# A banded-attention and expert block in which the route weights are spread by DMA through HBM, pair by pair, and the down product is one plain fp32 matmul

### What is the reference?

```python
q = (x @ Wq + bq).reshape(B, S, nh, hd)          # x is layer-normed; 16 heads of 8; k and v alike
scores = jnp.einsum('bqhd,bkhd->bhqk', q, k) / jnp.sqrt(hd)
scores = jnp.where(jnp.abs(idx[:, None] - idx[None, :]) <= 16, scores, -jnp.inf)
out = jnp.einsum('bhqk,bkhd->bqhd', softmax(scores), v).reshape(B, S, Hs) @ Wo + bo
x = x + layernorm(out)
scores = softmax(layernorm(x) @ classifier_weight.T)      # 40 experts, the last 8 are "zero" experts
_, topk_idx = top_k(scores + bias, 6)                     # w_full: 2.5 * score where chosen, else 0
out0 = h * w_full[:, 32:].sum(-1, keepdims=True)          # h = layernorm(x)
for Wgu, Wd, we in experts:                               # 32 routed experts, inner width 64
    gate, up = split(h @ Wgu.T, 2)
    out = out + we[:, None] * (silu(gate) * up @ Wd.T)
x = x + layernorm(out)
```

### What was edited?

The route weights are no longer spread by a TensorE product with a selector. They are written to HBM once for each sequence, and each pair's two rows are read back by two DMAs, each broadcasting one row to 64 partitions, into a ring of eight tiles, two pairs ahead. GpSimd multiplies by that tile (VectorE did, from PSUM); the high and low parts of the hidden tile are gone, and down is one plain fp32 product, five slots behind the gate instead of three. Up has two PSUM banks in turn. The second half of the expert weights is loaded on ScalarE's queue, in the first step's slot 0. The second norm goes from VectorE to ScalarE. For the last sequence the down products of the last four pairs and the final norm go by halves. Matmuls whose result is not read are put into the first two steps. The loop over the middle steps is written out, and the loads are issued slot by slot.

```diff
-    LAG = 3
+    GB, HB = 6, 4
+    LAG = 5
+    RING = 8
+    AHEAD = 2
+    AT_ONCE = 3
+    CLOCK_AT = {(-8, 0): (20, 0), (-5, 2): (6, 0), (0, 0): (8, 3), (1, 2): (8, 3), (2, 2): (8, 3), (3, 2): (8, 3)}
+    CLOCK_SECOND_AT = {(-8, 2): (6, 7), (-5, 2): (12, 11), (-3, 2): (3, 11)}
...
 # SyncE
+            def store_route(b):
+                sp.wait_ge(route_t_ready, b + 1)
+                for r in range(RING):
+                    at_least(sp, route_in[r], 32 * (PAIRS // RING) * b)
+                sp.dma_start(route_dram, route_t[:]).then_inc(route_out, 16)
+                sp.wait_ge(route_out, 16 * (b + 1))
+
+            def spread_route(e, p):
+                n = e * PAIRS + p
+                rows = route_dram.rearrange("(p e) t -> e p t", e=2)
+                at_least(sp, hidden_ready, n + 1 - RING)
+                for half in range(2):
+                    sp.dma_start(route_wide[INNER * half:INNER * (half + 1), n % RING, :],
+                                 rows[half, p:p + 1].partition_broadcast(INNER)).then_inc(route_in[n % RING], 16)
...
-            for half in range(2):
...
+            load_weights(sp, 0)
...
 # GpSimd
-            def hidden_low(e, p):
+            def weigh(e, p):
                 n = e * PAIRS + p
-                pool.wait_ge(h_hi_ready, n + 1)
+                pool.wait_ge(route_in[n % RING], 32 * (n // RING + 1))
+                pool.wait_ge(gated_ready, n + 1)
                 at_least(pool, down_done, n + 1 - HB)
-                pool.tensor_tensor(h_lo[:, p % HB, :], hidden[:, p % 2, :], h_hi[:, p % HB, :].bitcast(F32),
-                                   ALU.subtract).then_inc(h_lo_ready, 1)
+                pool.tensor_tensor(hidden[:, p % HB, :], gated[:, n % GB, :], route_wide[:, n % RING, :],
+                                   ALU.mult).then_inc(hidden_ready, 1)
...
 # ScalarE
+            def second_norm(b, a):
+                act.wait_ge(x1_rstd_ready, b + 1)
+                if a is not None:
+                    act.wait_ge(xn_turned, a + 1)
+                normalise(x2, lambda j: x1[:, j, :], a_rstd, x1_shift, x2_ready)
...
-            def hidden_high(e, p):
...
+                        if slot == 0:
+                            load_weights(act, 1)
...
 # VectorE
+                at_least(dve, hidden_ready, n + 1 - GB)
+                dve.tensor_tensor(gated[:, n % GB, :], silu_sb[:, p % 2, :], up_ps[p % 2][:],
+                                  ALU.mult).then_inc(gated_ready, 1)
...
-            def weigh(e, p):
...
 # TensorE
+            def keep_clock(count, turned_tiles=0):
...
+                for _ in range(count):
+                    pe.matmul(up_odd[:], ones_bf[:], bias_zero[:], start=True, stop=True, skip_group_check=True)
...
-            def spread_route(e, p):
...
             def expert_down(e, p):
                 n = e * PAIRS + p
-                pe.wait_ge(h_hi_ready, n + 1)
-                pe.wait_ge(h_lo_ready, n + 1)
+                if e == LAST:
+                    if p < PAIRS - HB:
...
+                        last_down(p, 0)
+                        last_down(p, 1).then_inc(down_done, 1)
+                    if p == PAIRS - 1:
+                        for q in range(PAIRS - HB, PAIRS):
+                            pe.wait_ge(hidden_ready, e * PAIRS + q + 1)
+                            last = last_down(q, 0)
+                        last.then_inc(y_half_done, 1)
+                        for q in range(PAIRS - HB, PAIRS):
+                            last_down(q, 1).then_inc(down_done, 1)
+                    return
+                pe.wait_ge(hidden_ready, n + 1)
...
-                three_products(y_ps[:], down_hi[:, p, :], down_lo[:, p, :], h_hi[:, p % HB, :], h_lo[:, p % HB, :],
-                               p == 0, p == PAIRS - 1).then_inc(down_done, 1)
+                pe.matmul(y_ps[:], down_t[:, p, :], hidden[:, p % HB, :], start=(p == 0),
+                          stop=(p == PAIRS - 1)).then_inc(down_done, 1)
```

More of the change, by code:

```diff
@@ L44, in shape_constants, with build_block @@
         band[:, b] = np.where(seen, 0.0, NEG)
[L45 to L53, removed]
+    return ident, band.reshape(P, nb * KW), own_head
+def build_block(nc, x, Wq, bq, Wk, bk, Wv, bv, Wo, bo, cls_w, cls_bias, w_gu, w_down, table, band, heads_table, out):
     NSEQ, S, _ = x.shape
@@ L109, in build_block @@
         gu_hi, gu_lo = (sb(n, [P, PAIRS, 2, P], F32R) for n in ("gu_hi", "gu_lo"))
-        down_hi, down_lo = (sb(n, [P, PAIRS, P], F32R) for n in ("down_hi", "down_lo"))
+        down_t = sb("down_t", [P, PAIRS, P])
         x_sb = sb("x_sb", [P, TILES, P])
@@ L156, in build_block @@
         top8 = sb("top8", [P, TILES, 8])
[L157 to L161, removed]
+        route_t = sb("route_t", [ROUTED, S])
+        route_wide = sb("route_wide", [P, RING, S])
+        route_dram = nc.dram_tensor("route_dram", [ROUTED, S], F32).ap()
+        pair_sb = sb("pair_sb", [P, 2 + GB + HB, S])
+        silu_sb, gated, hidden = pair_sb[:, 0:2], pair_sb[:, 2:2 + GB], pair_sb[:, 2 + GB:]
         y_t = k_f
@@ L235, in build_block @@
                      turn_x2=(-3, 0), logits=(-3, 1), values=(-1, 0), turn_route=(-1, 2),
[L236 to L239, removed]
+                     scores=((1, 1), (2, 2), (3, 2), (4, 2)), turn_y=(6, 0), mix_first=(7, 1))
@@ L258, in run_steps @@
             step(1, 0, None, 0)
-            with eng.Fori(2, NSEQ) as a:
+            for a in range(2, NSEQ):
                 step(a, a - 1, a - 2, a - 1)
@@ L262, in run_steps, with load_weights @@
             step(None, None, NSEQ - 1, None)
+        gu = w_gu[0:ROUTED].rearrange("(p e) (s i) h -> e i p s h", e=2, s=2)
+        down = w_down.rearrange("e h i -> h e i")
+        def load_weights(eng, half):
+            pairs = slice(HP * half, HP * (half + 1))
+            for e in range(2):
+                for s in range(2):
+                    eng.dma_start(gu_rows[half][INNER * e:INNER * (e + 1), :, s, :],
+                                 gu[e, :, pairs, s, :]).then_inc(gu_in[half], 16)
+            eng.dma_start(down_rows[half].rearrange("h p (e i) -> h (p e) i", e=2),
+                         down[:, 2 * HP * half:2 * HP * (half + 1), :]).then_inc(down_in[half], 16)
         block = ctx.enter_context(nc.Block())
@@ L298, in store, with store_last @@
                 sp.dma_start(out[bass.ds(e, 1)].rearrange("a (j p) h -> p (a j) h", p=P), res).then_inc(out_done, 16)
+            def store_last():
+                for half in range(2):
+                    sp.wait_ge(res_ready, LAST + HT * (half + 1))
+                    sp.dma_start(out[LAST, half * HT * P:(half + 1) * HT * P].rearrange("(j p) h -> p j h", p=P),
+                                 res[:, half * HT:(half + 1) * HT]).then_inc(out_done, 16)
             def keep(b):
@@ L307, in _ @@
             sp.dma_start(table_sb[:], table).then_inc(table_in, 16)
-            for dst, src in ((wq_sb, Wq), (wk_sb, Wk)):
+            for dst, src in ((wq_sb, Wq), (wk_sb, Wk), (own_head, heads_table)):
                 sp.dma_start(dst[:], src).then_inc(front_in, 16)
-            gu = w_gu[0:ROUTED].rearrange("(p e) (s i) h -> e i p s h", e=2, s=2)
-            down = w_down.rearrange("e h i -> h e i")
-            for half in range(2):
[L314 to L320, removed]
+            load_weights(sp, 0)
             for dst, src in ((wo_sb, Wo), (bv_sb, bv.rearrange("(p a) -> p a", a=1)), (cls_sb, cls_w),
@@ L325, in _, with step @@
             sp.wait_ge(dve_consts, DVE_SETS)
-            spread_values(0)
+            for c in range(4):
+                spread_values(0, c)
             load_x(1)
[L328 to L343, removed]
+            def step(a, b, late, early):
+                for slot in SLOTS:
+                    at = slot + AHEAD
+                    if at < 0 or at >= AT_ONCE:
+                        e, p = pair_of(at, late, early)
+                        if e is not None:
+                            spread_route(e, p)
+                    if early is not None and slot == 0:
+                        store_route(b)
+                        for p in range(AT_ONCE):
+                            spread_route(early, p)
+                    if a is not None and slot == SP_AT["parts"]:
+                        part_queries_keys(a)
+                    if a is not None and slot in SP_AT["values"]:
+                        spread_values(a, SP_AT["values"].index(slot))
+                    if b is not None and slot == SP_AT["x_again"]:
+                        load_x_again(b)
+                    if a is not None and a + 1 < NSEQ and slot == SP_AT["x"]:
+                        load_x(a + 1)
+                    if late is not None and slot == SP_AT["store"]:
+                        if late == LAST:
+                            store_last()
+                        else:
+                            store(late)
+                    if b is not None and slot == SP_AT["keep"]:
+                        keep(b)
```

(92 more changed lines are left out.)

179 lines of the change are left out of this document (97 added, 82 removed).

### What did one profiled run look like?

How to read it: one execution, slowest core, us unless ns; L and a number is a source line. 1 busy time by engine, 2 the same in 40 slices (tenths; PEclk the granted TensorE clock), 3 DMA queues, 4 the chain that set the end, 5 groups by cost and what they waited for, 6 DMA issues and landing times. The chain is left out here.

```text
span 318.6 us, 6281 instructions
## 1 busy us (share of the span) xinstructions
PE 237.6 (75%) x2195; PEld 176.7 (55%) x2207; DVE 236.8 (74%) x573; ACT 162.6 (51%) x262; POOL 123.5 (39%) x128
## 2 busy tenths in 40 slices
PE   0506548253879779997897999978889989899940
PEld 0206437133656458685564777656568657678820
DVE  3103889845996976989999888999996986856530
ACT  1503334051528825684389478645873484464422
POOL 4120000033041333763425577332643735675533
PEclk9965957785789997999999999999999999999995
DMA  6997311012313001023100410420003000002001
GB/s 134 238 185 133 78 28 36 2 33 53 68 25 101 1 4 35 1 55 67 25 2 1 134 33 0 105 32 7 0 26 108 3 0 0 0 19 82 1 1 33
DMA packets 30633, 15.05 MB, mean 47 GB/s; under 512 B 15722, under 2 KB 29842, under 8 KB 30482
## 3 DMA queue, kind: packets, MB, share of 16 engines
q1 hardware_dynamic: 29890, 13.37, 19.2%
q0 software_dynamic: 288, 1.31, 1.7%
q10 hardware_dynamic: 432, 0.07, 0.1%
HBM read 7.25 MB, written 1.05 MB: 26 GB/s over the span
## 5 line engine op out<-in xcount | busy, mean ns | idle before, releaser
L405 POOL TENSOR_TENSOR h_lo<-pair_sb,h_hi 128x512 fp32r<-128x512 f32 x64 | 83.6, 1307 | 111.3 <-ACT h_hi L535 111.2
L529 ACT ACTIVATE pair_sb<-gate_ps 128x512 f32<-128x512 f32 x64 | 38.2, 597 | 61.2 <-PE gate_ps L986 60.3
L750 DVE TENSOR_TENSOR pair_sb<-pair_sb,up_ps 128x512 f32<-128x512 f32 x64 | 43.5, 680 | 23.5 <-PE up_ps L986 19.0
L535 ACT ACTIVATE h_hi<-pair_sb 128x512 fp32r<-128x512 f32 x64 | 40.0, 625 | 13.8 <-DVE pair_sb L757 13.8
L757 DVE TENSOR_TENSOR pair_sb<-pair_sb,route_ps 128x512 f32<-128x512 f32 x64 | 43.8, 685 | 2.2
L1008 PE MATMUL route_ps<-route_t,select 128*128 128x512 f32 x64 | 28.1, 440 | 8.6 <-DVE pair_sb L757 7.9
L984 PE MATMUL up_ps<-x_hi,gu_hi 128*128 128x512 f32 x64 | 26.9, 420 | 5.0 <-DVE pair_sb L750 5.0
L984 PE MATMUL gate_ps<-x_hi,gu_hi 128*128 128x512 f32 x64 | 27.7, 433 | 2.9 <-ACT pair_sb L529 2.7
L984 PE MATMUL y_ps<-h_hi,down_hi 128*128 128x512 f32 x64 | 27.7, 433 | 2.3 <-POOL h_lo L405 2.2
L986 PE MATMUL gate_ps<-x_lo,gu_hi 128*128 128x512 f32 x64 | 25.7, 401 | 0.0
L366 POOL TENSOR_TENSOR x_rstd<-x_var,minus_half 128x4 f32<-128x4 f32 x4 | 4.1, 1017 | 55.5 <-DVE x_neg L631 55.5
(11 more groups left out here) (170 smaller groups left out, 467.1 us busy)
## 6 DMA issues: line engine op xcount, KB each, us to landing
qk_parts<-qk_split SPq DMA_DIRECT2D x48, 68.0 KB, 2.0
carry_kept<-carry_kept SPq DMA_DIRECT2D x4, 514.0 KB, 3.2
x_sb<-in_L_attn_x SPq DMA_DIRECT2D x4, 256.0 KB, 3.3
pair_sb<-in_L_ffn_gate_up_proj SPq DMA_DIRECT2D x4, 256.0 KB, 11.4
select<-selector POOLq DMA_DIRECT2D x1, 1024.0 KB, 10.6
carry_kept<-in_L_ffn_gate_up_proj SPq DMA_DIRECT2D x4, 256.0 KB, 7.4
heads_out<-in_L_attn_x SPq DMA_DIRECT2D x4, 256.0 KB, 2.8
out<-tail_sb SPq DMA_DIRECT2D x4, 256.0 KB, 2.3
```

The costliest lines, as they stand in the source:

```text
L405: pool.tensor_tensor(h_lo[:, p % HB, :], hidden[:, p % 2, :], h_hi[:, p % HB, :].bitcast(F32), ALU.subtract).then_inc(h_lo_ready, 1)
L529: act.activation(silu_sb[:, p % 2, :], gate_ps[:], ACT.Silu).then_inc(silu_ready, 1)
L535: act.activation(h_hi[:, p % HB, :], hidden[:, p % 2, :], ACT.Copy).then_inc(h_hi_ready, 1)
L750: dve.tensor_tensor(gated[:, p % 2, :], silu_sb[:, p % 2, :], up_ps[:], ALU.mult).then_inc(gated_ready, 1)
```

### How fast was the old version?

| what | before |
|---|---|
| time, median of 3 runs (lowest to highest) | 316.26 us (314.47 to 320.35) |
| span of the profiled execution | 318.6 us |
| TensorE / VectorE / ScalarE / GpSimd busy share | 75% / 74% / 51% / 39% |
| mean granted TensorE clock | 0.909 |
| final norm of sequences 1 to 4 begins (VectorE L764) at | 164.1, 224.2, 274.7, 308.9 us |
| starts of two successive gate products near the end | 299.17 and 301.48 us |

### Did it help?

New time over old: 0.906, so faster.

The changed kernel takes 287.69 us (median of four runs, 285.9 to 288.89) against 317.47 us before: a ratio of 0.906, with a 95% interval of 0.898 to 0.914. The profiled execution took 285.9 us, with a span of 284.1 us.

The account below looks back on a forecast made before the run. VectorE was taken to bound the middle, where attention overlaps expert pairs, and TensorE the end. 316 - 15 (middle) - 11 (start) - 3 (tail) + 4 (route's round trip and SyncE) = 291 us, 8 times in 10 within 280 to 305.

Parts of the forecast that it names:

- TensorE gains little in each pair: Down in each pair: one plain fp32 product, estimated 0.9 us, replaces four of 0.93 us; a pair stays near 2.3 us.
- The middle, 15 us by VectorE's relief: Steps overlapping attention and pairs: without the 0.685 us multiply per pair they fall to TensorE's work, 15 us gained.
- the first half-step: The first half-step of pairs, counted together with the middle steps in the 15 us gained.
- The start, 8 us by the queue and 3 us by the clock and shorter weight turning: Before the first scores: moving the weights' second half off SyncE's queue brings about 8 us, clock and weight turning some 3.
- The tail, 3 us: At the kernel's end: losing the rounding step and working by halves gains 3 us.
- 4 us lost to the route's round trip and SyncE's full queue: Loss of 4 us: waiting on the route's round trip, and SyncE's 16 value issues sharing its queue with two per pair.
- The way to 318 us: Slower case: SyncE falls behind, route tiles land late, GpSimd holds hidden tiles back; five to eight us more each step.
- the end stretch: Near the end, pairs almost alone: already at TensorE's pace, so it does not shrink.

### Why was the prediction right, and where its reasons were not?

**The main cause.** The kernel went from 317.5 to 287.7 us for two reasons. The larger is the elementwise work of each pair: VectorE is rid of the multiply by the route and ScalarE of the rounding pass, while GpSimd does the multiply in place of the low part, a pass of the same size (1.28 against 1.31 us). With the old work put back in the changed kernel (the multiply by the route on VectorE, a rounding pass on ScalarE, a low-part pass on GpSimd; TensorE left as changed) it took 310.0 us, 22.3 us more. The smaller is the start: with the second half of the expert weights issued on SyncE's queue again, ahead of the query and key parts, it took 294.6 us, 6.9 us more. That the two make up nearly all of the 29.8 us is in part chance. The put-back multiply reads its route from SBUF, where the old one read PSUM, and with the other two passes beside it its mean goes from 0.70 to 0.97 us; so the run shows that work sets the middle, and not to the microsecond how much each old pass cost.

**TensorE gains little in each pair.** This held. The prediction set one plain fp32 product at 0.9 us against four fp32r products of 0.93 us; at the end, where down goes by halves, the two halves take 0.86 us in the trace, and a pair 2.26 us instead of 2.31 us.

**The middle, 15 us by VectorE's relief.** The sum came out: the three sequences' pairs took 182.1 us before and 168.1 us after, 14.0 us less. Its parts did not, and that is luck. The prediction let a whole step fall to TensorE's work, from 60 to 50 and from 51 to 47 us between final norms, and set about one us for the first half-step. Between the same final norms the traces show 60.0 to 55.4 and 50.6 to 48.1 us, about half of that; the first sequence's 16 pairs made up for it with 7.2 us. VectorE was the limit in the halves with the scores alone: there it was busy 31.2 of 31.8 us, and now 24.65 of 27.3 us. In the halves with the routing TensorE was near its limit before and after (in sequence 2 27.3 of 28.2 and 27.4 of 28.1 us), so VectorE's relief bought nothing there. Nor do the halves with the scores run at TensorE's pace now (24.8 of 27.3 us busy). The eight pairs of each half, in us, by the starts of the silus:

| kernel | with the scores, sequences 2 and 3 | with the routing, sequences 2 and 3 |
|---|---|---|
| before | 31.8, 31.6 | 28.2, 27.1 |
| changed | 27.3, 27.3 | 28.1, 29.1 |
| and the multiply back on VectorE, GpSimd rid of it | 28.6, 28.6 | 28.6, 27.5 |
| and a GpSimd pass for each pair | 29.6, 29.6 | 31.2, 30.7 |
| and ScalarE's rounding pass | 31.3, 31.3 | 31.8, 30.1 |

The reason was too narrow as well. The prediction counted only the multiply, 0.685 us a pair. That multiply alone brings back 1.3 of the 4.5 us that a half with the scores had gained, and 2.0 us of the whole (289.7 us). GpSimd's pass beside it brings back 1.0 us of that half, ScalarE's rounding another 1.7 us; the whole takes 300.8 and 310.0 us. The prediction gave neither a term. ScalarE's pass must wait for VectorE's multiply (4.2 us in that half before, 5.8 us when put back) and stands in order ahead of a later silu; that this wait is how it costs time is argued from these rows, not tried alone. In the halves with the routing the put-back work takes longer than the kernel before did, so it says nothing on what the old passes cost there. Of the first sequence's 7.2 us it brings back 2.9 us; the rest is open. The granted clock in that sequence's second half was 0.95 before and 1.00 after.

The third sequence's half with the routing became 2.0 us longer, which the prediction had no step for: TensorE waited 2.1 us for the second norm, moved to ScalarE by this change, and its granted clock was 0.94 in that half, where it had been 1.00. The move of that norm was not undone in any run.

**The start, 8 us by the queue and 3 us by the clock and shorter weight turning.** The queue's 8 us were a good size: 6.9 us by the run that undoes it. The unread matmuls, put in for the clock, are worth nothing measurable: without them the kernel took 287.1 us. The trace's start shrank by 15.6 us, more than the queue explains: VectorE's first masking begins 11.0 us earlier (34.6 to 23.5 us), and from there to the division of the first sequence it is 4.4 us less. About 3 us of those are the bias setup and weight turning: between VectorE's last transposes of the first sequence and its division 5.4 us were spent before, and 2.3 us after. That part was not tried alone, and the traced execution of before is the slowest of its four runs.

**The tail, 3 us.** From the last silu to the end it is 16.4 us before and 13.7 us after: 2.7 us. With the old work put back and the halves kept it was 16.6 us, so no run shows that the halves bring anything.

**4 us lost to the route's round trip and SyncE's full queue.** No loss shows. GpSimd waited 40 us in all for the route tiles, the largest named wait of its multiply, and the six gated tiles can take such a wait up: with the DMA left out the kernel was not faster, 290.6 against 287.7 us. The way to 318 us that the prediction feared, SyncE falling behind, did not occur. Nor did the end stretch stay as it was: its 36.5 us became 34.3 us. About 0.7 us of that is the cheaper pair (15 times 0.05 us), and 1.0 us is time in which TensorE had stood idle for VectorE in its first half, during the third sequence's final norm (busy 19.24 of 20.19 us before, 18.83 of 18.83 us after).

**What else was ruled out.** With one PSUM bank for up the time is 288.0 us, and with down three slots behind instead of five 284.0 us: neither the second bank nor the longer lag is a source of the gain.

### What carries over to other kernels?

When several engines work in step in the same stretch, price a pass that moves or goes on its own engine and also by what it delays on the engines beside it, and test the passes together as well as one by one: one multiply alone cost 2.0 us here, the three passes 22.3 us. On a queue that issues in order, put what the next compute stage needs ahead of weights that are used later; 7 us hung on that order here. A long wait in the list of waits (40 us on GpSimd) can be free where a ring of tiles between the engines has room, and taking it away can even move that engine's work onto a neighbour's. A predicted sum that comes out is to be checked stretch by stretch: 14.0 us stood against 15 in the middle here, and none of its stretches gained what it was said to.

### What did the runs show of the hardware that was not expected?

GpSimd and VectorE slow each other, by which operands they read. VectorE's four masking instructions take 1.67 us together while GpSimd is idle, and 3.47 us beside two GpSimd passes, of which the first took 1.46 us instead of the mean 1.29 us. VectorE's multiply of two SBUF tiles has a mean of 703 ns without GpSimd's passes and 847 and 968 ns beside them, while the multiply of one SBUF tile by a PSUM bank stays at 0.68 us in all these runs. The Trainium skill, SBUF — State Buffer, section "Who interferes with whom", states that a VectorE instruction with two SBUF inputs contends with a GpSimd instruction that reads SBUF, that one with at most one SBUF input outside the two-port modes does not, and that a tensor_scalar in a two-port mode does. The durations of the multiplies here agree; in which mode the masking, a tensor_scalar, ran, no run here shows.

Leaving out DMA work made no kernel faster: without the route's reads GpSimd ran earlier, met VectorE's masking, and the halves with the scores took 30.4 and 30.6 us instead of 27.3 us. The whole took 290.6 against 287.7 us, with intervals that overlap.

TensorE's mean granted clock could fall from 0.72 to 0.57 in a 12 us stretch of the start, without its unread matmuls, and the time stayed: 287.1 against 287.7 us. TensorE stood there once for 4.1 us, waiting for a tile that ScalarE normed, which waited for GpSimd in its turn.
